# Moving the scaled inputs and their low parts from VectorE to GpSimd, and splitting halves 6 and 10 of the down projection, in an eight-core adapter and expert kernel

## The chip, the cores and the metric

The kernel runs on the 8 cores of one Trainium2 chip. Each core takes 8 of the 64 sequences, which are 256 tokens of 128 features, and does the whole computation for them; the cores exchange nothing, and all read the same weights. The metric is the device time of the slowest core in microseconds (us). All times here are in us unless marked ns.

## The reference, cut to what matters

Two residual stages are applied to x of shape (64, 32, 128). The first is a small adapter that is chosen by a language id, followed by a layer norm. The second is a mixture of eight experts and one shared expert, and all nine run on every token:

```python
x = x + _L0_cond_ref(x, itok_B_0_8, W1, b1, W2, b2, gamma, beta)   # adapter, layer norm
x = x + _L1_cond_ref(x, gates, shared_gate_prob, Wg, Wu, Wd, Sg, Su, Sd)

def _L1_cond_ref(...):
    g = jnp.einsum('bsd,edf->ebsf', h, Wg)
    u = jnp.einsum('bsd,edf->ebsf', h, Wu)
    expert_outs = jnp.einsum('ebsf,efd->ebsd', jax.nn.silu(g) * u, Wd)
    expert_output = jnp.einsum('be,ebsd->bsd', gating_probs, expert_outs)
    shared = jnp.einsum('bsf,fd->bsd', jax.nn.silu(h @ Sg) * (h @ Su), Sd)
    return (1.0 - sg) * expert_output + sg * shared
```

D is 128 and F is 512. The shared expert stands as ninth expert (number 8) in the kernel. The factor of an expert, which depends on the sequence alone, is multiplied into the input of its up projection.

## The kernel before, in words

**Start (up to about 13 us of the trace).** The adapter and the layer norm leave `x2T`, the second stage's input, as 128 features by 256 tokens. TensorE runs filler matmuls ahead and in between.

**Halves.** The nine experts are worked off in 18 halves g = 0 to 17; expert e has halves 2e and 2e+1, each of 256 of the 512 rows of F. For a half, `gate(g)` and `up(g)` each make two 128x256 products side by side in one PSUM bank; ScalarE takes silu of the gate bank (`silu_of`, L260), VectorE multiplies it with the up bank (`product`, L369) and leaves `h`, and `down_of(g)` adds the half's two products with the down weights into `down_ps`. TensorE's order is the written one (L553 to L569): step g is gate(g), up(g), then down_of(g-2).

**Plain and split products.** A plain product is one float32 matmul (L504, L515, L541), which the trace shows as two records. A split product (`three`, L493) is three float32r matmuls, high by high, low by high and high by low. Every gate and up from expert 1 on is split. Of the down projection the halves in the list `SPLIT` (L51) are split: 4, 5, 8, 9, 12 to 16.

**Making the parts.** A high part is a rounded copy made on ScalarE; a low part is the original less the high part, made on VectorE. For the gate and up weights these are `weight_high` (L262) and `weight_low` (L363); for the input of an expert's up projection, `input_high` (L266) and `input_low` (L359); for the down weights, `down_high` and `down_low` (L270, L379); for h, `h_high` and `h_low` (L275, L385). `scale_input` (L355) makes the scaled input `xs` of an expert on VectorE.

**Order of the work.** The queues of all engines are written by hand. Each step of VectorE's loop (L407) is: the product of half g, the low part of h of half g-1 if that half is split, and then, on the even half of an expert, the low part of the down weights, `input_low` of the next expert and `scale_input` of the one after; last, one half of the gate and up weights' low part of the expert two ahead. ScalarE's loop (L299) is laid out likewise. Between engines there are counting semaphores only. TensorE waits for `s_xslo` before the up of an expert's first half (L564), for `s_dlo` and `s_hlo` before a split down product (L526), and for `s_h` before gate(g), which reuses the bank of half g-3 (L556).

**GpSimd.** It sets up constants, computes `rstd` (L242) and has nothing after that.

Of the kernel before, what the change touches and what calls it, by code (L numbers as in the profile page):

```python
# [5 lines left out]
F32 = mybir.dt.float32  # L6
# [6 lines left out]
P = 128  # L13
# [6 lines left out]
def adapter_moe(nc, small, w2, tables, gate_up, down, outT):  # L20
# [23 lines left out]
    assert D == P and TT * P == N and B * S == N and CHUNK * 4 <= 2048 and HALVES == 2  # L44
    assert TAIL == 64 and B * E >= P - TAIL and TAIL + L <= P

    NP, NH = 3, 4
    LAG = 2
    WARM, FILL, FILL_COPY = 16, 8, 4

    SPLIT = [4, 5, 8, 9, 12, 13, 14, 15, 16]  # L51
    SPLIT_DOWN = sorted({g // HALVES for g in SPLIT})
    NS = 2

# [1 line left out]
    with ctx:  # L56
        def sb(name, shape, dt=F32):
            return ctx.enter_context(nc.sbuf_tensor(name, shape, dt))
# [4 lines left out]
        def sem(name):  # L63
            return ctx.enter_context(nc.semaphore(name))

        gu_raw = sb("gu_raw", [P, EX, 2, F])
        dn_raw = sb("dn_raw", [P, EX, F])
        gu_hi = sb("gu_hi", [P, EX - 1, 2, F], F32R)
        gu_lo = sb("gu_lo", [P, EX - 1, 2, F], F32R)

        at = [0, N, N + LA, N + LA + B * E, N + LA + B * E + KA, N + LA + B * E + KA + B, small.shape[1]]
        small_in = sb("small_in", [P, small.shape[1]])
# [89 lines left out]
        s_xs = sem("s_xs")  # L162
        s_xshi = sem("s_xshi")
        s_xslo = sem("s_xslo")
        s_whi = sem("s_whi")
        s_wlo = sem("s_wlo")
        s_dhi = sem("s_dhi")
# [58 lines left out]
        @block.gpsimd  # L226
        def _(pool):
            nc.gpsimd.memset(tables_in[:, :, :], 0.0).then_inc(s_zero_tab, 1)
            nc.gpsimd.iota(row_i[:, :], pattern=[[0, 1]], base=0, channel_multiplier=1).then_inc(s_row, 1)
            nc.gpsimd.memset(away[:, :, :], -FAR).then_inc(s_far, 1)  # L230
            pool.wait_ge(s_far, 1)
            kept = away[:, :, :].rearrange("p i c -> p (i c)")[:, 0:LA].rearrange("p (l a) -> p l a", a=A)
            nc.gpsimd.affine_select(out=kept, in_=kept, compare_op=ALU.not_equal, fill=0.0, base=0,
                                    pattern=[[-1, L], [0, A]], channel_multiplier=1).then_inc(s_away, 1)
            nc.gpsimd.memset(ident[:, :], 0.0).then_inc(s_zero, 1)
            pool.wait_ge(s_zero, 1)
            nc.gpsimd.affine_select(out=ident[:, :], in_=ident[:, :], compare_op=ALU.not_equal, fill=1.0, base=0,
                                    pattern=[[-1, P]], channel_multiplier=1).then_inc(s_ident, 1)
            nc.gpsimd.memset(neg_half[:, :], -0.5).then_inc(s_neg_half, 1)
            pool.wait_ge(s_neg_half, 1)  # L240
            pool.wait_ge(s_var, 1)
            nc.gpsimd.tensor_tensor(rstd[:, :], var_eps[:, :], neg_half[:, :], ALU.pow).then_inc(s_rstd, 1)  # L242

        @block.scalar
        def _(act):
            act.wait_ge(s_zero_tab, 1)
            act.dma_start(tables_in[0:L, :, :], tables).then_inc(s_tables, 16)
            act.wait_ge(s_neg_half, 1)
            nc.scalar.activation(warm[:, :], neg_half[:, 0:1], ACT.Silu)

            act.wait_ge(s_small, 16)
            for i, n in ((0, P), (2, TAIL)):
                act.wait_ge(s_hid_ps, i + 1)
                nc.scalar.activation(hid[0:n, i, :], hid_ps[i][0:n, 0:N], ACT.Relu, bias=b1_in[0:n, i:i + 1]).then_inc(s_hid, 1)

            def silu_of(g):
                act.wait_ge(s_gate, g + 1)
                if g >= NP:
                    act.wait_ge(s_h, g - NP + 1)
                nc.scalar.activation(silu[:, g % NP, :], gate_ps[g % NP][:, :], ACT.Silu).then_inc(s_silu, 1)  # L260

            def weight_high(e, m):  # L262
                act.wait_ge(s_gu[e], 16)
                nc.scalar.activation(gu_hi[:, e - 1, m, :], gu_raw[:, e, m, :], ACT.Copy).then_inc(s_whi, 1)  # L264

            def input_high(e):  # L266
                act.wait_ge(s_xs, e + 1)
                nc.scalar.activation(xs_hi[:, e, :], xs[:, e, :], ACT.Copy).then_inc(s_xshi, 1)

            def down_high(e):  # L270
                act.wait_ge(s_dn[e], 16)
                cols = split_cols(e)
                nc.scalar.activation(dn_hi[:, SPLIT_DOWN.index(e), cols], dn_raw[:, e, cols], ACT.Copy).then_inc(s_dhi, 1)

            def h_high(g):  # L275
                n = split_half(g)
                act.wait_ge(s_h, g + 1)
                if n >= NS:
                    act.wait_ge(s_down, SPLIT[n - NS] + 1)
                nc.scalar.activation(h_hi[:, n % NS, :], h[:, g % NH, :], ACT.Copy).then_inc(s_hhi, 1)  # L280

            weight_high(1, 0)
            act.wait_ge(s_gamma_ps, 1)
            nc.scalar.activation(gamma_tok[:, :, :].rearrange("p t d -> p (t d)"), gamma_ps[:, 0:TT * D],
                                 ACT.Copy).then_inc(s_gamma, 1)
            weight_high(1, 1)
            act.wait_ge(s_ident, 1)
            act.wait_ge(s_rstd, 1)
            nc.scalar.activation(diag[:, 1, :], ident[:, :], ACT.Copy, scale=rstd[:, 1:2]).then_inc(s_diag_act, 1)
            act.wait_ge(s_x2T_ps, 1)  # L290
            nc.scalar.activation(x2T[:, 0:P], x2T_ps[0][:, 0:P], ACT.Copy).then_inc(s_x2T, 1)
            act.wait_ge(s_x2T, TT)
            nc.scalar.activation(x2T_hi[:, :], x2T[:, :], ACT.Copy).then_inc(s_x2hi, 1)
            input_high(1)
            silu_of(0)
            silu_of(1)
            weight_high(2, 0)
            weight_high(2, 1)
            for g in range(2, G):  # L299
                if g == G - 1:  # L300
                    h_high(g - 1)
                silu_of(g)
                if split_half(g - 1) is not None and g < G - 1:
                    h_high(g - 1)
                e, half = divmod(g, HALVES)
                if half == 1 and e + 1 in SPLIT_DOWN:
                    down_high(e + 1)
                if half == 0 and e + 1 < EX:
                    input_high(e + 1)
                if e + 2 < EX:  # L310
                    weight_high(e + 2, half)

        @block.vector
        def _(dve):
# [47 lines left out]

            def weight_low(e, m):  # L363
                dve.wait_ge(s_whi, split_of(e, m))
                nc.vector.tensor_tensor(gu_lo[:, e - 1, m, :], gu_raw[:, e, m, :], gu_hi[:, e - 1, m, :].bitcast(F32),  # L365
                                        ALU.subtract).then_inc(s_wlo, 1)

            def product(g, cols, k=0):
# [38 lines left out]
            for g in range(2, G - 1):  # L407
                product_of(g)
                if split_half(g - 1) is not None:
                    h_low(g - 1)  # L410
                e, half = divmod(g, HALVES)
                if half == 0 and e in SPLIT_DOWN:
                    down_low(e)
                if half == 0 and e + 1 < EX:
                    input_low(e + 1)
                if half == 0 and e + 2 < EX:
                    scale_input(e + 2)
                if e + 2 < EX:
                    weight_low(e + 2, half)
            h_low(G - 2)  # L420
# [10 lines left out]
        def _(pe):  # L431
# [66 lines left out]
            def gate(g):  # L498
                e, half = divmod(g, HALVES)
                for k in range(PAIR):  # L500
                    f = slice((half * PAIR + k) * P, (half * PAIR + k + 1) * P)
                    ps = gate_ps[g % NP][:, k * N:(k + 1) * N]
                    if e == 0:
                        mm = nc.tensor.matmul(ps, gu_raw[:, e, 0, f], x2T[:, :], start=True, stop=True)  # L504
                    else:
                        mm = three(ps, gu_hi[:, e - 1, 0, f], gu_lo[:, e - 1, 0, f], x2T_hi[:, :], x2T_lo[:, :])
                mm.then_inc(s_gate, 1)

            def up(g):
                e, half = divmod(g, HALVES)  # L510
                for k in range(PAIR):
                    f = slice((half * PAIR + k) * P, (half * PAIR + k + 1) * P)
                    ps = up_bank(g, k)[:, k * N:(k + 1) * N]
                    if e == 0:
                        mm = nc.tensor.matmul(ps, gu_raw[:, e, 1, f], xs[:, e, :], start=True, stop=True)  # L515
                    else:
                        mm = three(ps, gu_hi[:, e - 1, 1, f], gu_lo[:, e - 1, 1, f], xs_hi[:, e, :], xs_lo[:, e, :])
                    if k == PAIR - 1 or g == G - 1:
                        mm.then_inc(s_up, 1)

# [32 lines left out]
            for g in range(2, G):  # L553
# [7 lines left out]
                gate(g)  # L561
                if half == 0:
                    pe.wait_ge(s_wlo, split_of(e, 1))
                    pe.wait_ge(s_xslo, e)  # L564
                up(g)
                if g >= LAG:
                    down_of(g - LAG)
# [53 lines left out]
```

## Time and profile before

| | us |
|---|---|
| three runs | 58.14, 58.24, 61.66 (median 58.24) |
| profiled execution | 58.09 |
| its span, slowest core (core 4) | 56.6 |
| spans of the eight cores | 55.5 to 56.6 |

| engine | busy us | share of the span |
|---|---|---|
| TensorE (PE) | 52.2 | 92% |
| VectorE (DVE) | 40.7 | 72% |
| ScalarE (ACT) | 32.7 | 58% |
| GpSimd (POOL) | 2.7 | 5% |

The span runs from the first to the last instruction of a core; the 1.5 us between span and time lie around it. A share is a mean over the whole span. The granted TensorE clock is 1.0 of full speed on all cores. Ends of TensorE's records are modelled, so its pace is read from start to start.

### The profile page before, as it was taken

To read this page: it belongs to the slowest core of one execution; us is meant where nothing else is said; L and a number is where in the kernel's file an instruction comes from. 1 tells how busy PE (TensorE), PEld (TensorE's weight loads), DVE (VectorE), ACT (ScalarE), POOL (GpSimd) and SP (SyncE) were. 2 spreads that over 40 slices of the span, in tenths; PEclk is the share of its full clock that TensorE was granted. 3 is DMA by queue.
4 is the path that set the end of the run, shared out by engine and by line. 5 is a ranking of instruction groups with operands and counts; after the bars stand their busy time and mean duration, and the time that the engine had idled before them with its cause. 6 is when DMAs were issued, how large, how long until landed. Compare 5 with 4: busy or idle time off the path is not lost.

```text
span 56.6 us, 1261 instructions; the slowest of 8 cores (55.5 to 56.6 us)
## 1 busy us (share of the span) xinstructions
PE 52.2 (92%) x367; PEld 47.7 (84%) x367; DVE 40.7 (72%) x87; ACT 32.7 (58%) x64; POOL 2.7 (5%) x12
## 2 busy tenths in 40 slices
PE   2998999999999999999999999999999999999900
PEld 2664799967899999999999999999999999997700
DVE  0204464679548998899899699899699999299130
ACT  0073081645874695675986855987939957734000
POOL 3720000400000000000000000000000000000000
PEclk9999999999999999999999999999999999999999
DMA  0499799998798999999400000000000000000002
GB/s 0 47 294 293 180 327 307 287 356 264 240 214 323 409 361 327 290 367 316 184 29 12 0 0 0 0 0 0 0 0 0 0 0 12 0 6 0 0 0 93
DMA packets 3050, 7.83 MB, mean 138 GB/s; under 512 B 346, under 2 KB 612, under 8 KB 3044
## 3 DMA queue, kind: packets, MB, share of 16 engines
q1 hardware_dynamic: 3024, 7.74, 45.7%
q8 instruction: 3, 0.05, 0.3%
q14 instruction: 3, 0.02, 0.1%
q10 hardware_dynamic: 20, 0.01, 0.1%
HBM read 7.62 MB, written 0.13 MB: 137 GB/s over the span
## 4 chain that ended last, share of the span: by engine, by line
PE 86%; DMA 7%; issue 1%; DVE 1%; DVEq 0%
PE down_ps L541 14%; PE gate_ps L494 7%; PE gate_ps L495 7%; PE gate_ps L496 7%; DMA small_in<-in_small 7%; PE up_ps L494 6%; PE up_ps L496 6%; PE up_ps L495 6%; PE down_ps L494 4%; PE down_ps L496 4%; PE down_ps L495 4%; PE gate_ps L504 3%; PE gate_ps L443 3%; PE up_ps L515 3%; PE gate_ps L436 2%; PE gate_ps L469 1%
## 5 line engine op out<-in xcount | busy, mean ns | idle before, releaser
L260 ACT ACTIVATE silu<-gate_ps 128x512 f32<-128x512 f32 x18 | 10.8, 598 | 9.0 <-PE gate_ps L496 8.6
L369 DVE TENSOR_TENSOR h<-up_ps,silu 128x512 f32<-128x512 f32 (+1 forms) x18 | 12.1, 673 | 4.5 <-ACT silu L260 2.9
L365 DVE TENSOR_TENSOR gu_lo<-gu_raw,gu_hi 128x512 fp32r<-128x512 f32 x16 | 10.9, 686 | 0.0
L494 PE MATMUL gate_ps<-x2T_hi,gu_hi 128*128 128x256 f32 x32 | 10.7, 334 | 0.0
L264 ACT ACTIVATE gu_hi<-gu_raw 128x512 fp32r<-128x512 f32 x16 | 9.8, 622 | 0.0
L541 PE MATMUL down_ps<-h,dn_raw 128*128 128x256 f32 x36 | 9.2, 379 | 0.0
L495 PE MATMUL gate_ps<-x2T_hi,gu_lo 128*128 128x256 f32 x32 | 9.0, 280 | 0.0
L496 PE MATMUL gate_ps<-x2T_lo,gu_hi 128*128 128x256 f32 x32 | 8.9, 279 | 0.0
L496 PE MATMUL up_ps<-xs_lo,gu_hi 128*128 128x256 f32 x31 | 8.7, 281 | 0.0
L494 PE MATMUL up_ps<-xs_hi,gu_hi 128*128 128x256 f32 x31 | 8.7, 281 | 0.0
L495 PE MATMUL up_ps<-xs_hi,gu_lo 128*128 128x256 f32 x31 | 8.7, 279 | 0.0
L541 PEld LDWEIGHTS down_ps<-h,dn_raw 128*128 128x128 f32 x36 | 6.2, 190 | 0.5
L495 PEld LDWEIGHTS gate_ps<-x2T_hi,gu_lo 128*128 128x128 f32 x32 | 6.1, 190 | 0.2
L494 PEld LDWEIGHTS gate_ps<-x2T_hi,gu_hi 128*128 128x128 f32 x32 | 6.1, 189 | 0.2
L436 PE MATMUL gate_ps<-const-bfloat16-1.0 128*128 128x256 bf16 x28 | 5.2, 354 | 1.1 <-PEq L573 1.1
L388 DVE TENSOR_TENSOR h_lo<-h,h_hi 128x512 fp32r<-128x512 f32 x9 | 6.1, 683 | 0.0
L280 ACT ACTIVATE h_hi<-h 128x512 fp32r<-128x512 f32 x9 | 5.6, 623 | 0.9 <-DVE h L369 0.9
L496 PEld LDWEIGHTS gate_ps<-x2T_lo,gu_hi 128*128 128x128 f32 x32 | 6.1, 189 | 0.0
L496 PEld LDWEIGHTS up_ps<-xs_lo,gu_hi 128*128 128x128 f32 x31 | 5.8, 188 | 0.0
L494 PEld LDWEIGHTS up_ps<-xs_hi,gu_hi 128*128 128x128 f32 x31 | 5.8, 188 | 0.0
L495 PEld LDWEIGHTS up_ps<-xs_hi,gu_lo 128*128 128x128 f32 x31 | 5.8, 188 | 0.0
L494 PE MATMUL down_ps<-h_hi,dn_hi 128*128 128x256 f32 x18 | 5.2, 290 | 0.0
(92 smaller groups left out, 77.5 us busy)
## 6 DMA issues: line engine op xcount, KB each, us to landing
gu_raw<-in_gate_up SPq DMA_DIRECT2D x9, 512.0 KB, 12.7
dn_raw<-in_down SPq DMA_DIRECT2D x9, 256.0 KB, 14.6
small_in<-in_small SPq DMA_DIRECT2D x1, 329.5 KB, 3.7
w_in<-in_w SPq DMA_DIRECT2D x1, 192.0 KB, 4.0
outT<-result SPq DMA_DIRECT2D x1, 128.0 KB, 1.8
tables_in<-in_tables ACTq DMA_DIRECT2D x1, 10.0 KB
```

The lines of the kernel that those rows point to most:

```text
L260: nc.scalar.activation(silu[:, g % NP, :], gate_ps[g % NP][:, :], ACT.Silu).then_inc(s_silu, 1)
L264: nc.scalar.activation(gu_hi[:, e - 1, m, :], gu_raw[:, e, m, :], ACT.Copy).then_inc(s_whi, 1)
L280: nc.scalar.activation(h_hi[:, n % NS, :], h[:, g % NH, :], ACT.Copy).then_inc(s_hhi, 1)
L365: nc.vector.tensor_tensor(gu_lo[:, e - 1, m, :], gu_raw[:, e, m, :], gu_hi[:, e - 1, m, :].bitcast(F32), ALU.subtract).then_inc(s_wlo, 1)
L369: nc.vector.tensor_tensor(h[:, g % NH, cols], up_bank(g, k)[:, cols], silu[:, g % NP, cols], ALU.mult).then_inc(s_h, 1)
L388: nc.vector.tensor_tensor(h_lo[:, n % NS, :], h[:, g % NH, :], h_hi[:, n % NS, :].bitcast(F32), ALU.subtract).then_inc(s_hlo, 1)
L436: nc.tensor.matmul(fill_ps[:, 0:N], filler[:, 0:P], filler, start=True, stop=True)
L443: nc.tensor.matmul(hid_ps[i][:, 0:N], small_in[:, N + i * P:N + (i + 1) * P], x_in, start=True, stop=False)
L494: nc.tensor.matmul(ps, a_hi, b_hi, start=first, stop=False)
L495: nc.tensor.matmul(ps, a_lo, b_hi, start=False, stop=False)
L496: return nc.tensor.matmul(ps, a_hi, b_lo, start=False, stop=last)
L541: mm = nc.tensor.matmul(down_ps[:, 0:N], dn_raw[:, e, d], h[:, g % NH, k * N:(k + 1) * N], start=g == 0 and k == 0, stop=g == G - 1 and k ...
```

## The change

- `scale_input` of experts 3 to 8 (6 operations) and `input_low` of experts 2 to 8 (7 operations) are made by GpSimd instead of VectorE. GpSimd goes through the steps g = 2 to 15: it waits for silu and up of half g, the same two semaphores for which VectorE's product of that half waits, and then makes `xs` of expert e+2 on an even half, or `xs_lo` of expert e+1 on an odd one. The low part also waits for ScalarE's high part. New semaphores carry the results to ScalarE and TensorE.
- `SPLIT` takes in halves 6 and 10. Each gets the high and low part of h (128x512) and of its half of the down weights (128x256), and its down product becomes six float32r matmuls in place of two float32 ones.
- The parts of the gate and up weights lie in 5 buffers that are used in turn instead of 8 of their own, with a wait of ScalarE on `s_up` for experts 6 to 8.

```diff
...
 
-    NP, NH = 3, 4
+    NP, NH, NW = 3, 4, 5
     LAG = 2
...
 
-    SPLIT = [4, 5, 8, 9, 12, 13, 14, 15, 16]
+    SPLIT = [4, 5, 6, 8, 9, 10, 12, 13, 14, 15, 16]
     SPLIT_DOWN = sorted({g // HALVES for g in SPLIT})
...
         dn_raw = sb("dn_raw", [P, EX, F])
-        gu_hi = sb("gu_hi", [P, EX - 1, 2, F], F32R)
-        gu_lo = sb("gu_lo", [P, EX - 1, 2, F], F32R)
+        gu_hi = sb("gu_hi", [P, NW, 2, F], F32R)
+        gu_lo = sb("gu_lo", [P, NW, 2, F], F32R)
 
...
             nc.gpsimd.tensor_tensor(rstd[:, :], var_eps[:, :], neg_half[:, :], ALU.pow).then_inc(s_rstd, 1)
+            pool.wait_ge(s_coef, 2)
+            pool.wait_ge(s_x2T, TT)
+            for g in range(2, G - 2):
+                e, half = divmod(g, HALVES)
+                pool.wait_ge(s_silu, g + 1)
+                pool.wait_ge(s_up, g + 1)
+                if half == 0 and e + 2 < EX:
+                    nc.gpsimd.tensor_tensor(by_batch(xs[:, e + 2, :]), by_batch(x2T[:, :]), each_token(coef[:, e + 2, :]),
+                                            ALU.mult).then_inc(s_xs_pool, 1)
+                elif half == 1:
+                    pool.wait_ge(s_xshi, e + 1)
+                    nc.gpsimd.tensor_tensor(xs_lo[:, e + 1, :], xs[:, e + 1, :], xs_hi[:, e + 1, :].bitcast(F32),
+                                            ALU.subtract).then_inc(s_xslo_pool, 1)
 
...
                 act.wait_ge(s_gu[e], 16)
-                nc.scalar.activation(gu_hi[:, e - 1, m, :], gu_raw[:, e, m, :], ACT.Copy).then_inc(s_whi, 1)
+                if e > NW:
+                    act.wait_ge(s_up, HALVES * (e - NW + 1))
+                nc.scalar.activation(gu_hi[:, e % NW, m, :], gu_raw[:, e, m, :], ACT.Copy).then_inc(s_whi, 1)
 
             def input_high(e):
-                act.wait_ge(s_xs, e + 1)
+                if e <= 2:
+                    act.wait_ge(s_xs, e + 1)
+                else:
+                    act.wait_ge(s_xs_pool, e - 2)
                 nc.scalar.activation(xs_hi[:, e, :], xs[:, e, :], ACT.Copy).then_inc(s_xshi, 1)
...
                 dve.wait_ge(s_whi, split_of(e, m))
-                nc.vector.tensor_tensor(gu_lo[:, e - 1, m, :], gu_raw[:, e, m, :], gu_hi[:, e - 1, m, :].bitcast(F32),
+                nc.vector.tensor_tensor(gu_lo[:, e % NW, m, :], gu_raw[:, e, m, :], gu_hi[:, e % NW, m, :].bitcast(F32),
                                         ALU.subtract).then_inc(s_wlo, 1)
...
                     down_low(e)
-                if half == 0 and e + 1 < EX:
-                    input_low(e + 1)
-                if half == 0 and e + 2 < EX:
-                    scale_input(e + 2)
                 if e + 2 < EX:
...
                     else:
-                        mm = three(ps, gu_hi[:, e - 1, 0, f], gu_lo[:, e - 1, 0, f], x2T_hi[:, :], x2T_lo[:, :])
+                        mm = three(ps, gu_hi[:, e % NW, 0, f], gu_lo[:, e % NW, 0, f], x2T_hi[:, :], x2T_lo[:, :])
                 mm.then_inc(s_gate, 1)
...
                     else:
-                        mm = three(ps, gu_hi[:, e - 1, 1, f], gu_lo[:, e - 1, 1, f], xs_hi[:, e, :], xs_lo[:, e, :])
+                        mm = three(ps, gu_hi[:, e % NW, 1, f], gu_lo[:, e % NW, 1, f], xs_hi[:, e, :], xs_lo[:, e, :])
                     if k == PAIR - 1 or g == G - 1:
...
                     pe.wait_ge(s_wlo, split_of(e, 1))
-                    pe.wait_ge(s_xslo, e)
+                    if e == 1:
+                        pe.wait_ge(s_xslo, 1)
+                    else:
+                        pe.wait_ge(s_xslo_pool, e - 1)
                 up(g)
```

VectorE, around halves 6 and 7. `h` is a product, `h_lo` a low part of h, `xs_lo` and `xs` the input's low part and scaled input, `gu_lo` and `dn_lo` the weights' low parts. Before:

```order
L369 TENSOR_TENSOR h<-up_ps,silu 128x512 [waits s_down,s_silu,s_up]
L388 TENSOR_TENSOR h_lo<-h,h_hi 128x512 [waits s_hhi]
L361 TENSOR_TENSOR xs_lo<-xs,xs_hi 128x256 [waits s_xshi]
L356 TENSOR_TENSOR xs<-x2T,coef 128x256
L365 TENSOR_TENSOR gu_lo<-gu_raw,gu_hi 128x512 [waits s_whi]
L369 TENSOR_TENSOR h<-up_ps,silu 128x512 [waits s_down,s_silu,s_up]
L365 TENSOR_TENSOR gu_lo<-gu_raw,gu_hi 128x512 [waits s_whi]
```

And changed:

```order
L389 TENSOR_TENSOR h<-up_ps,silu 128x512 [waits s_down,s_silu,s_up]
L408 TENSOR_TENSOR h_lo<-h,h_hi 128x512 [waits s_hhi]
L402 TENSOR_TENSOR dn_lo<-dn_raw,dn_hi 128x256 [waits s_dhi]
L385 TENSOR_TENSOR gu_lo<-gu_raw,gu_hi 128x512 [waits s_whi]
L389 TENSOR_TENSOR h<-up_ps,silu 128x512 [waits s_down,s_silu,s_up]
L408 TENSOR_TENSOR h_lo<-h,h_hi 128x512 [waits s_hhi]
L385 TENSOR_TENSOR gu_lo<-gu_raw,gu_hi 128x512 [waits s_whi]
```

The two 128x256 operations on the input are gone from the even half; a 128x256 low part of down weights and, one half later, a 128x512 low part of h have come.

GpSimd after its last operation of before, the first six of thirteen new ones:

```order
L244 TENSOR_TENSOR rstd<-var_eps,neg_half 128x2 [waits s_neg_half,s_var]
L252 TENSOR_TENSOR xs<-x2T,coef 128x256 [waits s_coef,s_x2T,s_silu,s_up]
L256 TENSOR_TENSOR xs_lo<-xs,xs_hi 128x256 [waits s_silu,s_up,s_xshi]
L252 TENSOR_TENSOR xs<-x2T,coef 128x256 [waits s_silu,s_up]
L256 TENSOR_TENSOR xs_lo<-xs,xs_hi 128x256 [waits s_silu,s_up,s_xshi]
L252 TENSOR_TENSOR xs<-x2T,coef 128x256 [waits s_silu,s_up]
L256 TENSOR_TENSOR xs_lo<-xs,xs_hi 128x256 [waits s_silu,s_up,s_xshi]
```

Each new operation waits for both silu and up of its half; nothing of this stream was there before.

The streams also change in length. In the built programs every wait is an instruction of its own. Counted so from 0 at the first instruction of VectorE's stream, the product of half 1 has number 60 before and after; the product of half 16 has number 189 before and 177 after; after the change number 188 is the wait ahead of the second part of the last half's product, and number 189 that part. GpSimd's stream grows from 30 to 80 instructions; its number 60 is the wait on `s_up` ahead of `xs_lo` of expert 6, made in half 11, and number 59 the wait on `s_silu` of that half. ScalarE's number 60 is the wait for the gate of half 5, before and after.

## Rows read from the trace of the kernel before

**Rows 1.** All waits of TensorE: engine, line, what for: us, times, longest.

```profile
PE gate_ps L436 <- PEq L573: 1.1, 1, 1.1
PE gate_ps L443 <- DMA small_in<-in_small: 0.2, 1, 0.2
```

**Rows 2.** Stretches from step to step (second gate matmuls): engines' busy us, clock.

```profile
27.96:30.08 2.12, 2.12 (x20) 2.12 (x19) 2.12 (x6) 1.94 (x5) 0.00 (x0) 1.00 0.09 34
30.08:32.34 2.26, 2.26 (x18) 2.16 (x17) 1.80 (x4) 1.71 (x4) 0.00 (x0) 1.00 0.03 7
```

**Rows 3.** Groups by line and shape: busy us, mean ns, idle before.

```profile
L388 DVE TENSOR_TENSOR h_lo<-h,h_hi 128x512 fp32r<-128x512 f32 x9 | 6.1, 683 | 0.0
L280 ACT ACTIVATE h_hi<-h 128x512 fp32r<-128x512 f32 x9 | 5.6, 623 | 0.9 <-DVE h L369 0.9
L356 DVE TENSOR_TENSOR xs<-x2T,coef 128x256 f32<-128x256 f32 x9 | 3.7, 419 | 0.1
```

**Rows 4.** Timeline of VectorE, halves 6 to 8: start, us, what.

```profile
27.39 0.69 DVE L369 TENSOR_TENSOR h<-up_ps,silu 128x512 f32<-128x512 f32 x1 [0.20 <-ACT silu L260]
27.99 0.68 DVE L388 TENSOR_TENSOR h_lo<-h,h_hi 128x512 fp32r<-128x512 f32 x1
...
29.26 0.69 DVE L365 TENSOR_TENSOR gu_lo<-gu_raw,gu_hi 128x512 fp32r<-128x512 f32 x1
29.87 0.68 DVE L369 TENSOR_TENSOR h<-up_ps,silu 128x512 f32<-128x512 f32 x1
...
31.62 0.69 DVE L369 TENSOR_TENSOR h<-up_ps,silu 128x512 f32<-128x512 f32 x1 [0.46 <-ACT silu L260]
```

**Rows 5.** Timeline of ScalarE, silu of halves 7 and 8.

```profile
28.73 0.60 ACT L260 ACTIVATE silu<-gate_ps 128x512 f32<-128x512 f32 x1 [0.18 <-PE gate_ps L496]
...
29.75 0.62 ACT L264 ACTIVATE gu_hi<-gu_raw 128x512 fp32r<-128x512 f32 x1
30.85 0.60 ACT L260 ACTIVATE silu<-gate_ps 128x512 f32<-128x512 f32 x1 [0.48 <-PE gate_ps L496]
```

**Rows 6.** Timeline of TensorE, first matmul of up(8).

```profile
30.54 0.28 PE L494 MATMUL up_ps<-xs_hi,gu_hi 128*128 128x256 f32 x1
```

**Rows 7.** Groups of GpSimd by line and shape.

```profile
L233 POOL TENSOR_SCALAR_AFFINE_SELECT away<-away 128x320 bf16<-128x320 bf16 x1 | 0.5, 519 | 0.1
L237 POOL TENSOR_SCALAR_AFFINE_SELECT ident<-ident 128x128 f32<-128x128 f32 x1 | 0.3, 292 | 0.2 <-POOL ident L235 0.2
```

**Rows 8.** Timeline, GpSimd's last operation and the VectorE operation that waits for it.

```profile
10.45 0.70 POOL L242 TENSOR_TENSOR rstd<-var_eps,neg_half 128x2 f32<-128x2 f32 x1 [7.31 <-DVE var_eps L345]
...
11.26 0.28 DVE L353 TENSOR_SCALAR diag<-ident,rstd 128x128 f32<-128x128 f32 x1 [0.28 <-POOL rstd L242]
```

**Rows 9.** Timeline of VectorE, products of halves 1 and 16, last low part.

```profile
17.16 0.69 DVE L369 TENSOR_TENSOR h<-up_ps,silu 128x512 f32<-128x512 f32 x1 [0.57 <-PE up_ps L515]
...
49.60 0.69 DVE L369 TENSOR_TENSOR h<-up_ps,silu 128x512 f32<-128x512 f32 x1 [1.18 <-ACT silu L260]
...
51.18 0.69 DVE L388 TENSOR_TENSOR h_lo<-h,h_hi 128x512 fp32r<-128x512 f32 x1
```

**Rows 10.** Timeline, matmuls of up(1), silu of half 16, TensorE's end.

```profile
14.76 1.89 PE L515 MATMUL up_ps<-xs,gu_raw 128*128 128x256 f32 x8
...
48.45 0.60 ACT L260 ACTIVATE silu<-gate_ps 128x512 f32<-128x512 f32 x1 [0.70 <-PE gate_ps L496]
...
50.84 0.28 PE L496 MATMUL spare_ps<-xs_lo,gu_hi 128*128 128x256 f32 x1
51.03 0.36 PE L494 MATMUL down_ps<-h_hi,dn_hi 128*128 128x256 f32 x1
...
52.01 0.36 PE L494 MATMUL down_ps<-h_hi,dn_hi 128*128 128x256 f32 x1
...
52.80 1.03 PE L541 MATMUL down_ps<-h,dn_raw 128*128 128x256 f32 x4
```

**Rows 11.** DMA queues and kinds: packets, MB, share of 16 engines.

```profile
q14 instruction: 3, 0.02, 0.1%
```

More of the change, by code:

```diff
@@ L164, in adapter_moe @@
         s_xslo = sem("s_xslo")
+        s_xs_pool = sem("s_xs_pool")
+        s_xslo_pool = sem("s_xslo_pool")
         s_whi = sem("s_whi")
```

## The prediction

> **What bounds the kernel now.** I read the waits of TensorE first. In the whole execution it waits 1.1 us for its first constant and 0.2 us for the first input, and nothing after that is listed [rows 1]. So from the first gate on TensorE sets the pace, at full clock. The steps have two lengths: with a split down product it takes 2.12 us from one second gate matmul to the next, with a plain one 2.26 [rows 2]. VectorE is the next limit. Around halves 6 and 7 it works without a break, and the product of half 7 starts at 29.87 although its silu ended at 28.73 + 0.60 = 29.33 [rows 4, 5]. Last I read the end of TensorE's timeline. There are two small stops there that the list of waits leaves out: the down product of half 15 starts at 51.03, 0.19 after the matmul before it where the pace is 0.12, and that of half 16 starts at 52.01, not 0.71 but 0.98 later [rows 10]. Both wait for low parts of h, and so for VectorE.
>
> **Two more split halves.** Halves 6 and 10 go from 2.26 to 2.12: 2 x 0.14 = 0.28 off TensorE, which waits for nothing there [rows 1, 2]. The new parts must be hidden. For each half ScalarE gets a high part of h (0.62 long, the next operation following after 0.52) and one of 256 weight columns, no longer than that; VectorE gets a low part of h (0.68) and one of 128x256, which has the shape of the scaled input (0.42) [rows 3]. On ScalarE the tight place is half 7: its last operation starts at 29.75; with the new one ahead it starts at 30.27 and is done at about 30.79, and the next silu starts at 30.85 [rows 5]. It just fits. On VectorE half 6 comes out even: following operations start 0.60 apart when 512 wide [rows 4] and, the records being 0.08 longer than that, 0.34 apart when 256 wide. From 27.39 on: product, low part of h, low part of down weights, weights' low part, 0.60 + 0.60 + 0.34 + 0.60, so to 29.53. Product 7 could start 0.17 after silu (as product 8 does, 31.62 after 30.85 + 0.60 [rows 4, 5]), at 29.50. So the low part of half 6 is made from 30.13 to about 30.8, ahead of its use after up(8), which begins at 30.54 and lasts 0.7. Cost nothing; without that cover VectorE would hold up the down products.
>
> **Thirteen operations move to GpSimd.** VectorE gives up 13 x 0.34 = 4.4 us of its pace and takes on 2 x (0.60 + 0.34) = 1.9. As TensorE waits for none of it, that alone moves nothing. What counts is the seven low parts on GpSimd, since each is queued right ahead of an up of TensorE, and all later matmuls stand behind it. In half 7 GpSimd may start at about 29.50, and TensorE wants the result for up(8) at 30.54 [rows 6], so 1.04 later; from the end of a VectorE record to the matmul that waits for it go 0.14 (51.18 + 0.69 = 51.87, then 52.01 [rows 9, 10]); GpSimd's end is seen by VectorE after 0.11 (10.45 + 0.70, then 11.26 [rows 8]). The operation may take 0.90 in three of the seven (those with a split down product between) and 1.04 in the other four.
>
> How long it takes no row shows. The lower bound: GpSimd's one-input operations cost (519 - 292)/(320 - 128) = 1.18 ns per element and 140 ns besides [rows 7], so 0.44 for 256 elements, if a second input were free. If it cost as much again, 0.74. Its only two-input operation took 0.70 for two elements, but computes a power [rows 8]. I take 0.65, nearest to the one with two inputs, and keep 0.44 to 0.74; all of it fits in 0.90. The Trainium skill ("GPSIMD Engine Reference", section "Elementwise — side-by-side cycle accounting") gives 4497 ns for 2048 elements against 2293 on VectorE; in proportion that is an estimate of 0.56, and the sum would be the same.
>
> **The late products.** Product 16 does not start 0.17 after its silu (48.45 + 0.60 = 49.05) but at 49.60, 0.38 later than the rule, with VectorE idle for 1.18 [rows 9, 10]. Product 1 is late likewise: up(1) ends at 14.76 + 1.89 = 16.65, and it starts at 17.16, after 0.51 [rows 9, 10]. Their places in VectorE's stream are 60 and 189, about 128 apart, and the trace has three small instruction transfers on one queue, 0.02 MB in all [rows 11]. I read this as a crossing from one block of instructions to the next, at numbers 60 and 188, which costs about 0.38 where the engine has nothing queued. In the changed stream product 16 is number 177, and 188 falls between the two parts of the last product. There VectorE is busy for 0.34 more with the first part, and TensorE reaches the second only after two further matmuls of down(17). So product 16 starts 0.38 earlier, and down(15) follows up(17) at the pace: 0.12 after 50.84, so 50.96. Down(16) comes at 51.67 (its low part: high part started by 50.1, done 50.7, low part 50.81 to 51.50), the last down at 52.38, not 52.80 [rows 10]. That is 0.42. "Runtime: NRT & Kernel Launch" in the Trainium skill (section "Instruction fetch mechanics") says that crossing a block costs one small bump that is mostly hidden; by that rule alone there is nothing to win here and the sum is 57.9, but the rows show a late product at both places.
>
> The same crossing now exists on GpSimd. Number 60 of its longer stream lies behind the wait for silu of half 11, so `xs_lo` of expert 6 would start 0.38 late: 0.38 + 0.65 against 0.90 is 0.13 too long. I charge 0.15. ScalarE's number 60 is the same wait as before.
>
> **Edits at nothing.** The five weight buffers: for expert 6 the new wait asks for up(3), whose work is five steps back by then. TensorE's `s_xslo_pool` is the same kind of wait as the one replaced.
>
> **Sum.** 58.09 (profiled execution) - 0.28 - 0.42 + 0.15 = 57.54, so 57.5. The profiled execution lies 0.15 under the median of the runs shown. Chance 0.50, between 57.2 (GpSimd at 0.44, no charge, all gains a little larger) and 57.8.
>
> **Rivals.**
>
> *The late product stays* (0.20): it is tied to something else, or shows up at product 17 where TensorE waits. Against it speak the two places at that distance; for it, that the cause is inferred. Then the end gives nothing: 57.5 + 0.42 = 57.9.
>
> *GpSimd and VectorE take turns* (0.15): GpSimd runs freely beside a product, whose one operand comes from PSUM, but not beside the low parts, which read two tensors of SBUF. Nothing in this trace shows both at work. With 0.65 to 0.74 and a start 0.05 to 0.1 after the product, VectorE's next operation is held 0.1 to 0.24, and in halves 7 and 11, where it has no time to spare, the next operation of GpSimd waits that long: 0.24 + 0.74 against 0.90 is 0.1 in the first and, with the crossing, 0.45 in the second. 57.6 to 58.1. "SBUF — State Buffer" in the Trainium skill (section Who interferes with whom) states just this: a VectorE instruction with two SBUF inputs and a GpSimd instruction that reads SBUF lock each other out.
>
> *GpSimd too slow for TensorE* (0.13; slower than before): if the operation needs over 0.90, each of the low parts stops TensorE ahead of an up, with 0.08 more for the matmul that restarts (0.20 in place of 0.12). At 1.25, three times VectorE's 0.42 [rows 3], that is 3 x 0.35 + 4 x 0.21 + 7 x 0.08 = 2.45, and 0.38 at the crossing: 58.09 - 0.70 + 2.83 = 60.2. The gains are eaten up from about 0.97 on, and 2% are passed from about 1.15 on. No row excludes it; the slope of rows 7 speaks against it.
>
> **How the numbers follow.** The likeliest case gives 57.5. The range goes from 57.2 to 58.5, which takes in the late product that stays, the taking of turns and the mild end of the slow GpSimd; what lies outside is most of that rival and a gain beyond all terms (0.02). 2%, about what a measurement of this kernel can tell from no change, is 1.2 us: faster than 57.1 needs gains that I cannot name (0.04); slower than 59.4 needs GpSimd at over 1.15 (0.09); within 2% 0.87.
>
> **What would show it.** Steps 6 and 10 at 2.12. The mean of GpSimd's 128x256 operations between 0.44 and 0.74. No wait of TensorE before an up, save about 0.1 to 0.2 at up(12), where GpSimd's operation starts late. Product 16 at 0.17 after its silu, and the last three down products following each other at the pace. If VectorE's low parts of h grow beyond 0.68, or start later than the operation before them allows, the engines take turns. Wrong would be: stops of 0.2 or more ahead of up(4), up(6), up(8); or product 16 as late as before.

## The result, and the profile after

The changed kernel takes 57.76 us (median of 9 runs, 57.61 to 64.15) against 58.23 for the kernel before: 0.9914 of it, 95% interval 0.989 to 0.9938. Its profiled execution took 57.61, that of before 58.09; the sum was 57.54. Some executions are some per cent slower, most of them at a lower granted clock on some cores (0.88 on two in the one of 64.15); ratios, and the times of the experiments, are of the others. The page of the changed kernel, engines' busy times and the queue of [rows 11]:

```profile
PE 52.0 (93%) x371; PEld 48.1 (86%) x371; DVE 39.9 (71%) x78; ACT 34.4 (61%) x68; POOL 12.2 (22%) x25
q14 instruction: 4, 0.03, 0.2%
```

GpSimd's 9.5 us more (2.7 before) are the thirteen operations. They are read in the groups by shape (busy, mean ns | idle before), with VectorE's low parts of h beside them, which were 683 ns in [rows 3]:

```profile
L408 DVE TENSOR_TENSOR h_lo<-h,h_hi 128x512 fp32r<-128x512 f32 x11 | 8.1, 732 | 0.0
L256 POOL TENSOR_TENSOR xs_lo<-xs,xs_hi 128x256 fp32r<-128x256 f32 x7 | 5.4, 775 | 12.8 <-ACT silu L275 12.8
L252 POOL TENSOR_TENSOR xs<-x2T,coef 128x256 f32<-128x256 f32 x6 | 4.1, 686 | 14.3 <-PE up_ps L512 8.3 <-ACT silu L275 5.9
```

**A sharper ruler.** From the start of VectorE's first product to the start of the result, the eight cores of a profiled execution agree within 0.04 us, before and changed (within 0.08 in the experiments, one core of e4 aside). This *stretch* is used for all kernels below. VectorE's timeline has both ends (start, us, what, [idle before]), TensorE's the second matmul of gate(17). Before (core 4):

```profile
15.89 0.69 DVE L369 TENSOR_TENSOR h<-up_ps,silu 128x512 f32<-128x512 f32 x1 [0.94 <-PE up_ps L515]
49.68 0.28 PE L495 MATMUL gate_ps<-x2T_hi,gu_lo 128*128 128x256 f32 x1
53.93 0.42 DVE L428 TENSOR_TENSOR result<-down_ps,x2T 128x256 f32<-128x256 f32 x1 [1.40 <-PE down_ps L541]
```

And changed (core 1):

```profile
15.91 0.69 DVE L389 TENSOR_TENSOR h<-up_ps,silu 128x512 f32<-128x512 f32 x1 [0.94 <-PE up_ps L531]
49.59 0.28 PE L511 MATMUL gate_ps<-x2T_hi,gu_lo 128*128 128x256 f32 x1
53.44 0.42 DVE L444 TENSOR_TENSOR result<-down_ps,x2T 128x256 f32<-128x256 f32 x1 [1.28 <-PE down_ps L557]
```

The stretch went from 38.05 (mean of the cores) to 37.53: 0.52 less. From that matmul of gate(17) on it is 4.25 before and 3.85 now, so 0.40 came at the end; ahead of it 33.79 and 33.68, so only 0.11 in the middle.

**The middle.** Steps 4, 8 and 12 between second gate matmuls, in the table of stretches, on core 1 (length, then busy us of PE, PEld, DVE, ACT, POOL, clock, DMA share, GB/s); the second answers to the second row of [rows 2]:

```profile
21.16:23.55 2.39, 2.39 (x18) 2.24 (x17) 1.79 (x4) 1.68 (x4) 1.09 (x2) 1.00 0.98 315
30.09:32.23 2.14, 2.14 (x20) 2.14 (x19) 2.03 (x4) 2.14 (x5) 0.82 (x2) 1.00 0.00 0
38.76:40.91 2.15, 2.15 (x21) 2.15 (x19) 2.04 (x4) 2.15 (x5) 0.49 (x2) 1.00 0.00 0
```

As means of the eight cores, steps 8 and 12, where down(6) and down(10) now are split, fell from 2.26 to 2.15 each. Step 4 grew from 2.28 to 2.37, and step 16 from 2.12 to 2.15; no other step changed by more than 0.02. The clock is full in all three.

**The end.** Silu 16, product 16, and TensorE where up(17) ends and down(15) begins, where down(16) begins, and at its last matmuls, which answer to [rows 9, 10]:

```profile
48.33 0.60 ACT L275 ACTIVATE silu<-gate_ps 128x512 f32<-128x512 f32 x1 [0.70 <-PE gate_ps L512]
49.10 0.69 DVE L389 TENSOR_TENSOR h<-up_ps,silu 128x512 f32<-128x512 f32 x1 [0.73 <-ACT silu L275]
...
50.75 0.28 PE L512 MATMUL spare_ps<-xs_lo,gu_hi 128*128 128x256 f32 x1
50.87 0.28 PE L510 MATMUL down_ps<-h_hi,dn_hi 128*128 128x256 f32 x1
...
51.59 0.28 PE L510 MATMUL down_ps<-h_hi,dn_hi 128*128 128x256 f32 x1
...
52.30 1.03 PE L557 MATMUL down_ps<-h,dn_raw 128*128 128x256 f32 x4
```

Product 16 starts 0.17 after its silu (48.33 + 0.60 = 48.93) and no longer 0.55. Both stops ahead of the last split down products are gone: down(15) starts 0.12 after the matmul before it in place of 0.19, and down(16) 0.72 after down(15) in place of 0.98.

**Step 4.** What VectorE, GpSimd and TensorE do in steps 2 to 4, each from its timeline:

```profile
18.13 1.71 DVE L385 TENSOR_TENSOR gu_lo<-gu_raw,gu_hi 128x512 fp32r<-128x512 f32 x2
20.36 0.68 DVE L385 TENSOR_TENSOR gu_lo<-gu_raw,gu_hi 128x512 fp32r<-128x512 f32 x1
...
18.25 1.03 POOL L252 TENSOR_TENSOR xs<-x2T,coef 128x256 f32<-128x256 f32 x1 [7.09 <-PE up_ps L512]
20.64 0.99 POOL L256 TENSOR_TENSOR xs_lo<-xs,xs_hi 128x256 fp32r<-128x256 f32 x1 [1.36 <-ACT silu L275]
22.88 0.62 POOL L252 TENSOR_TENSOR xs<-x2T,coef 128x256 f32<-128x256 f32 x1 [1.24 <-PE up_ps L512]
25.32 0.74 POOL L256 TENSOR_TENSOR xs_lo<-xs,xs_hi 128x256 fp32r<-128x256 f32 x1 [1.82 <-ACT silu L275]
...
21.64 0.28 PE L512 MATMUL gate_ps<-x2T_lo,gu_hi 128*128 128x256 f32 x1
21.78 0.35 PE L510 MATMUL up_ps<-xs_hi,gu_hi 128*128 128x256 f32 x1
21.98 0.28 PE L511 MATMUL up_ps<-xs_hi,gu_lo 128*128 128x256 f32 x1
```

From its third operation on GpSimd takes 0.62 for a scaled input and 0.74 for a low part. Its first two take 1.03 and 0.99, and the pair of low parts on VectorE beside the first takes 1.71. The second ends at 21.63; 0.15 later, at 21.78, up(4) begins. It costs TensorE 0.02 ahead of up(4) and, at the second matmul (0.20 in place of 0.12), 0.08 more: 0.1, what step 4 grew by.

### The profile page after: what moved, and what is told of

It reads as the page before. It is cut to its first block, busy times and chain, and to the rows that moved or that the text cites. A ratio compares the mean times of both kernels' runs of the same rounds, so it can differ in the third digit from the quotient of the medians.

```text
span 56.0 us, 1323 instructions; the slowest of 8 cores (54.7 to 56.0 us)
## 1 busy us (share of the span) xinstructions
PE 52.0 (93%) x371; PEld 48.1 (86%) x371; DVE 39.9 (71%) x78; ACT 34.4 (61%) x68; POOL 12.2 (22%) x25
## 4 chain that ended last, share of the span: by engine, by line
PE 93%; DVE 1%; issue 1%; DVEq 0%
PE down_ps L557 11%; PE gate_ps L452 9%; PE up_ps L510 7%; PE gate_ps L510 7%; PE gate_ps L511 7%; PE gate_ps L512 7%; PE up_ps L512 7%; PE up_ps L511 6%; PE down_ps L512 5%; PE down_ps L510 5%; PE down_ps L511 5%; PE gate_ps L520 4%; PE up_ps L531 3%; PE gate_ps L459 3%; PE gate_ps L485 1%; PE up_ps L485 1%
## 5 line engine op out<-in xcount | busy, mean ns | idle before, releaser
L256 POOL TENSOR_TENSOR xs_lo<-xs,xs_hi 128x256 fp32r<-128x256 f32 x7 | 5.4, 775 | 12.8 <-ACT silu L275 12.8
L408 DVE TENSOR_TENSOR h_lo<-h,h_hi 128x512 fp32r<-128x512 f32 x11 | 8.1, 732 | 0.0
L252 POOL TENSOR_TENSOR xs<-x2T,coef 128x256 f32<-128x256 f32 x6 | 4.1, 686 | 14.3 <-PE up_ps L512 8.3
L557 PE MATMUL down_ps<-h,dn_raw 128*128 128x256 f32 x28 | 7.2, 379 | 0.0
L300 ACT ACTIVATE h_hi<-h 128x512 fp32r<-128x512 f32 x11 | 6.9, 623 | 0.5 <-DVE h L389 0.5
L512 PE MATMUL down_ps<-h_lo,dn_hi 128*128 128x256 f32 x22 | 6.2, 283 | 0.0
L511 PE MATMUL down_ps<-h_hi,dn_lo 128*128 128x256 f32 x22 | 6.2, 282 | 0.0
L510 PE MATMUL down_ps<-h_hi,dn_hi 128*128 128x256 f32 x22 | 6.2, 282 | 0.0
```

Source lines behind the costliest of these rows:

```text
L256: nc.gpsimd.tensor_tensor(xs_lo[:, e + 1, :], xs[:, e + 1, :], xs_hi[:, e + 1, :].bitcast(F32), ALU.subtract).then_inc(s_xslo_pool, 1)
L408: nc.vector.tensor_tensor(h_lo[:, n % NS, :], h[:, g % NH, :], h_hi[:, n % NS, :].bitcast(F32), ALU.subtract).then_inc(s_hlo, 1)
L510: nc.tensor.matmul(ps, a_hi, b_hi, start=first, stop=False)
L511: nc.tensor.matmul(ps, a_lo, b_hi, start=False, stop=False)
L512: return nc.tensor.matmul(ps, a_hi, b_lo, start=False, stop=last)
L557: mm = nc.tensor.matmul(down_ps[:, 0:N], dn_raw[:, e, d], h[:, g % NH, k * N:(k + 1) * N], start=g == 0 and k == 0, stop=g == G - 1 and k ...
```

## The experiments

What had to be told apart: whether the end came from VectorE's crossing from one block of instructions to the next, where GpSimd's crossing lies and what it costs, what made step 4 longer, and what each half of the change does alone. Times are medians of several runs unless said otherwise; ratios are to the kernel before in the same session.

**e1: only VectorE's count moved, in the kernel before.** Four waits that are fulfilled already stand behind product 1, so product 16 has number 193 in place of 189.

```diff
+            for _ in range(4):
+                dve.wait_ge(s_row, 1)
```

> The kernel before, with four waits that are long fulfilled put into VectorE's stream after the product of half 1. Product 16 moves from number 189 to 193, so that number 188 falls ahead of the low part of h of half 14, where VectorE has work queued. Theory A, product 16 was late because it stood at a crossing between two blocks of the instruction stream: it starts 0.17 after its silu, the stops ahead of down(15) and down(16) go, and the time falls by 0.42, from 58.23 to 57.8. Rival B, the lateness belongs to the work of half 16: it stays 0.5 behind its silu and the time stays at 58.2.

Measured: 57.75, ratio 0.9935 (0.9905 to 0.9964); stretch 37.68, 0.37 less than before. VectorE's timeline:

```profile
49.41 0.69 DVE L369 TENSOR_TENSOR h<-up_ps,silu 128x512 f32<-128x512 f32 x1 [0.81 <-ACT silu L260]
```

It starts 0.17 after silu on every core. Instructions that do nothing, added to VectorE's stream, made the kernel faster: the place in the stream was the cause. Four waits alone give 0.37 of the 0.52 that the whole change gives.

**e2: the crossing put back into the changed kernel.** Twelve fulfilled waits behind products 2 to 5 give product 16 number 189 again.

```diff
+                for _ in range(3 if g < 6 else 0):
+                    dve.wait_ge(s_row, 1)
```

> The changed kernel, with three long fulfilled waits behind each of VectorE's products 2 to 5. Product 16 is number 189 again, as in the kernel before. Theory A: it starts 0.5 to 0.55 after its silu, TensorE stops ahead of down(15) and down(16), and the time rises by 0.4, from 57.76 to 58.15. Rival B (the gain at the end comes from VectorE having less to do): product 16 stays at 0.17 and the time at 57.8.

Measured: 58.26, ratio 1.0029 (1.0005 to 1.0054); stretch 37.92, 0.39 more than the changed kernel. Timelines of VectorE and TensorE:

```profile
49.53 0.69 DVE L389 TENSOR_TENSOR h<-up_ps,silu 128x512 f32<-128x512 f32 x1 [1.10 <-ACT silu L275]
...
51.64 0.28 PE L514 MATMUL down_ps<-h_lo,dn_hi 128*128 128x256 f32 x1
51.94 0.36 PE L512 MATMUL down_ps<-h_hi,dn_hi 128*128 128x256 f32 x1
```

Product 16 is 0.54 to 0.55 after its silu again, and the stop ahead of down(16) is back (0.30 where the pace is 0.12). Both directions give the same 0.37 to 0.39.

That the place is the edge of a block of instructions, as the prediction took it, is supported by the instruction queue of [rows 11]. One 8 KB transfer on it follows VectorE's instruction number 188 by 0.64 to 0.70 on most cores (by 0.94 at most) and moves with it: on the cores shown it starts at 50.20 before, 48.34 in e1, 50.10 here. As it comes after the delay, the delay is no wait for that transfer; what it consists of stays open.

**e3: VectorE keeps the first scaled input and the first low part**, and GpSimd starts in step 4.

```diff
-            for g in range(2, G - 2):
+            for g in range(4, G - 2):
...
+                if g == 2:
+                    input_low(2)
+                    scale_input(3)
...
```

> The changed kernel, but the scaled input of expert 3 and the low part of expert 2's input stay on VectorE, in step 2; GpSimd begins with step 4. Theory C, GpSimd's first two operations (1.03 and 0.99 instead of 0.62 and 0.74) were held up by VectorE's subtractions with two operands in SBUF, and so up(4) stopped: the stop of 0.11 at up(4) goes, all 128x256 operations of GpSimd last 0.62 to 0.74, time 57.65. Rival D, GpSimd's first operations are slow because they are the first of their kind there: the first two, now in steps 4 and 5, last about 1.0 as well, and up(6) stops instead.

Measured: 57.67, ratio 0.9935 (0.9908 to 0.9961); stretch 37.44. Timelines of VectorE and GpSimd:

```profile
17.77 1.29 DVE L385 TENSOR_TENSOR gu_lo<-gu_raw,gu_hi 128x512 fp32r<-128x512 f32 x2
...
22.53 0.62 POOL L252 TENSOR_TENSOR xs<-x2T,coef 128x256 f32<-128x256 f32 x1 [11.71 <-ACT silu L275]
24.87 0.74 POOL L256 TENSOR_TENSOR xs_lo<-xs,xs_hi 128x256 fp32r<-128x256 f32 x1 [1.73 <-ACT silu L275]
```

GpSimd's first two operations are not slow for being first; they were slow for what VectorE did beside them. Without that overlap the pair takes 1.29, step 4 is back at 2.28, and 0.09 is won. The weights' DMA is not the cause: in the changed kernel GpSimd's third operation takes 0.62 in a stretch in which the DMA engines are 0.98 busy (step 4 above).

**e4: GpSimd's count moved by four** fulfilled waits ahead of its loop.

```diff
+            for _ in range(4):
+                pool.wait_ge(s_neg_half, 1)
```

> The changed kernel, with four long fulfilled waits in GpSimd's stream ahead of its loop. In the changed kernel the scaled input in step 12 starts 0.54 after its silu where the others of its kind start 0.20 to 0.21 after theirs; its waits are numbers 63 and 64. Theory A for GpSimd: the crossing moves on to the low part of step 11, which then starts 0.6 instead of 0.27 after its silu; it ends about 0.33 later and up(12) stops for 0.3: time 58.05. Rival: the lateness in step 12 has another cause, stays there, and the time stays at 57.8.

Measured: 58.10, ratio 1.0002 (0.9975 to 1.0029); stretch 37.86 on seven cores, 0.33 more. (On the eighth, core 5, it is 39.11: ScalarE waited 3.24 for weights there, and up(4) stopped for 1.1.) One operation of the changed kernel's GpSimd timeline starts late, the `xs` of step 12, 0.54 after its silu where the others take 0.20; no step shows a stop for it:

```profile
38.40 0.74 POOL L256 TENSOR_TENSOR xs_lo<-xs,xs_hi 128x256 fp32r<-128x256 f32 x1 [1.58 <-ACT silu L275]
40.80 0.62 POOL L252 TENSOR_TENSOR xs<-x2T,coef 128x256 f32<-128x256 f32 x1 [1.66 <-ACT silu L275]
```

In e4 the late one is the `xs_lo` of step 11, and up(12) starts 0.39 after the matmul before it:

```profile
38.86 0.74 POOL L258 TENSOR_TENSOR xs_lo<-xs,xs_hi 128x256 fp32r<-128x256 f32 x1 [1.91 <-ACT silu L277]
40.84 0.62 POOL L254 TENSOR_TENSOR xs<-x2T,coef 128x256 f32<-128x256 f32 x1 [1.25 <-PE up_ps L514]
...
39.74 0.36 PE L512 MATMUL up_ps<-xs_hi,gu_hi 128*128 128x256 f32 x1
```

The crossing on GpSimd is real, and at the low part it costs 0.33. The traces hold the waits too, and show its place: number 64, the wait on `s_up`, still comes at its time (40.35 in the changed kernel, in step 12; 38.35 in e4, in step 11), and number 65 is late. In the changed kernel that is `xs` itself, at 40.80; in e4 it is the next wait, at 38.75, 0.40 later where the waits otherwise follow each other after 0.06. That is five further than predicted. Here too an 8 KB transfer on the instruction queue follows, 0.64 and 0.68 later, at 41.44 and 39.43: in the changed kernel it is the one more than before, four in place of three.

**e5: the split alone.** `SPLIT` and the buffers of the change; `xs` and `xs_lo` stay on VectorE.

```diff
...
-            for g in range(2, G - 2):
...
+                if half == 0 and e + 1 < EX:
+                    input_low(e + 1)
+                if half == 0 and e + 2 < EX:
+                    scale_input(e + 2)
...
```

> Halves 6 and 10 split and five weight buffers, as in the changed kernel, but the scaled inputs and their low parts stay on VectorE, as before. Product 16 is number 197, so its lateness should be gone here too. From VectorE's first product to the result the kernel before takes 38.05, the changed one 37.53. Theory E, VectorE has no room for the new parts: the low part of h of half 6 ends about 0.4 too late and down(6) stops TensorE, and likewise down(10): 38.05 - 0.28 - 0.40 + 0.75 = 38.1, time 58.2. Theory F, the room is there without GpSimd: 37.4, faster than the changed kernel, time 57.6.

Measured: 58.32, ratio 1.0043 (1.0017 to 1.0069); stretch 38.28, although product 16 is early here too (0.17). VectorE's low part of h(6), and TensorE ahead of down(6):

```profile
30.75 0.68 DVE L390 TENSOR_TENSOR h_lo<-h,h_hi 128x512 fp32r<-128x512 f32 x1
...
31.08 0.28 PE L498 MATMUL up_ps<-xs_lo,gu_hi 128*128 128x256 f32 x1
31.59 0.36 PE L496 MATMUL down_ps<-h_hi,dn_hi 128*128 128x256 f32 x1 [0.23 <-DVE h_lo L390]
```

The low part ends at 31.43, and down(6) starts 0.51 after the matmul before it (0.12 is the pace), down(10) 0.49. Steps 8 and 12 become 2.57, 0.3 longer than unsplit. VectorE has no room for the two splits; GpSimd's help makes it.

**e6: the move alone**, with its five weight buffers.

```diff
-    SPLIT = [4, 5, 6, 8, 9, 10, 12, 13, 14, 15, 16]
+    SPLIT = [4, 5, 8, 9, 12, 13, 14, 15, 16]
```

> The changed kernel with the old list of split halves: only the move to GpSimd and the weight buffers. Product 16 is number 169. If the two split halves are worth 0.28, the move costs 0.15 in stops ahead of ups, and the shorter stream gives 0.39 at the end: from product 0 to the result 38.05 - 0.39 + 0.15 = 37.81, time 58.0. If moving work off VectorE were a gain in itself: below 37.6.

Measured: 58.12, ratio 1.0003 (0.9977 to 1.0029); stretch 37.83, 0.30 more than the changed kernel: what the two splits give. Product 16 is at 0.17, so here too the end is won, 0.41; 0.18 of it is lost again ahead of gate(17), in steps 4, 8, 12 and 16, half of that in step 4 (2.37). In the stretch the move still gains 0.22, which the ratio does not tell from nothing.

**e7: one more read by GpSimd.** Behind each of its operations a product of `x2T` with itself goes into a scratch buffer.

```diff
...
+                if g > 2:
+                    pool.wait_ge(s_extra, g - 2)
...
+                nc.gpsimd.tensor_tensor(scratch[:, 0:N], x2T[:, :], x2T[:, :], ALU.mult).then_inc(s_extra, 1)
```

> The changed kernel, with one more GpSimd operation behind each step's (a 128x256 product that reads SBUF twice and goes to a tile nobody uses). It runs when VectorE makes low parts. Theory G, the two engines take turns at reading: the VectorE operation behind each product grows from 0.68 to up to 1.3, VectorE has over 1 us more per expert than it has time, and TensorE waits: 1 to 3 us longer from product 0 to the result. Rival H, they run beside each other: VectorE's means stay at 0.68 to 0.73 and 37.5 stays.

Measured: 58.82 in one run; stretch 38.50, 0.97 more, just under the range expected. VectorE's and GpSimd's timelines:

```profile
25.92 0.83 DVE L413 TENSOR_TENSOR h_lo<-h,h_hi 128x512 fp32r<-128x512 f32 x1
26.67 1.10 DVE L390 TENSOR_TENSOR gu_lo<-gu_raw,gu_hi 128x512 fp32r<-128x512 f32 x1
28.29 1.12 DVE L413 TENSOR_TENSOR h_lo<-h,h_hi 128x512 fp32r<-128x512 f32 x1
...
26.17 1.06 POOL L262 TENSOR_TENSOR scratch<-x2T 128x256 f32<-128x256 f32 x1
28.25 0.61 POOL L262 TENSOR_TENSOR scratch<-x2T 128x256 f32<-128x256 f32 x1
```

**e8: the same with a fill of 768 columns**, which reads nothing.

```diff
...
+                nc.gpsimd.memset(scratch[:, :], 0.0).then_inc(s_extra, 1)
```

> As the kernel with the extra read, but the additional GpSimd operation only writes (a fill of 128x768, about 0.7 long). If only reads of SBUF take turns: VectorE's means and 37.5 stay as in the changed kernel. If any GpSimd work beside VectorE's low parts holds them up: as slow as with the extra read.

Measured: 57.96 in one run (a second took 63.69); stretch 37.73, 0.20 more. Both engines at the second of the two places:

```profile
28.10 0.68 DVE L413 TENSOR_TENSOR h_lo<-h,h_hi 128x512 fp32r<-128x512 f32 x1
...
28.15 0.74 POOL L262 MEMSET scratch<- 128x768 f32 x1
```

A fill beside it leaves VectorE's low part at 0.68; a read stretches it to 1.12. And it is a taking of turns, not a sharing: the read at 28.25 runs its full 0.61 and holds `h_lo` for 0.44, while the one at 26.17 waits for an `h_lo` that runs until 26.75 and then holds `gu_lo`. The 0.20 is another thing: the added wait on `s_extra` makes GpSimd's low parts start 0.32 to 0.33 after silu in place of 0.26, and within up(8), up(12) and up(16) the second matmul follows the first after 0.19, where the pace is 0.12.

**e9 and e10: the changed kernel and the kernel of e3 once more**, side by side in five rounds.

> The changed kernel as it is, beside the next one on one chip. All theories: 57.6 to 57.8 us, 0.991 to 0.993 of the kernel before; from the first product of VectorE to the start of the result 37.53 us, step 4 2.39 us.

> The kernel of e3 a second time: VectorE makes the first scaled input and the first low part, GpSimd starts one step later. Theory C (the first two operations of GpSimd and VectorE's low parts hold each other up in steps 2 and 3): 37.44 us from the first product to the start of the result, 0.09 us under the changed kernel, so 0.998 of it, which five rounds may just not tell apart. Rival (the stop at the fourth up product comes from elsewhere): 37.53 us, equal to the changed kernel.

Measured: 57.71, ratio 0.9943 (0.9908 to 0.9978), stretch 37.53; and 57.66, ratio 0.993 (0.9898 to 0.9961), stretch 37.43. The kernel of e3 is ahead by 0.1 in the stretch on all cores both times; the times alone don't tell it from the changed kernel, but tell both from the kernel before.

## Why it came out so, step by step

- **The two splits, 0.28**: steps 8 and 12 came out at 2.15, not 2.12, and gave 0.11 each, 0.23; with the move already there the splits are worth 0.30 (e6). The prediction's last part calls them steps 6 and 10, after the halves; they are the steps in which down(6) and down(10) stand. The cover named, VectorE relieved, was needed: without it the splits cost 0.3 each (e5).
- **The late product, 0.42**: the mechanism was right, a crossing that is tied to the place in the stream (e1, e2); the term measured 0.37 to 0.40. So the first rival, that it stays, fell. The Trainium skill ("Runtime: NRT & Kernel Launch", section "Instruction fetch mechanics") has such a crossing mostly hidden. That holds for VectorE's number 188 in the changed kernel, where its first part of the last product ends at 51.70 and the second starts at 51.73, but not where the crossing stands behind a wait that TensorE's next work hangs on: there it cost 0.37 to 0.40 (product 16) and 0.33 (e4).
- **GpSimd's operation, 0.65**: 0.62 for a scaled input and 0.74 for a low part, undisturbed. The seven that count are the low parts, at the upper end of what was weighed (0.44 to 0.74); that the slope came so near owes something to luck, as its two rows in [rows 7] differ in type (bf16 and f32). The room of 0.90 sufficed; the rival of a GpSimd too slow fell. The estimate from "GPSIMD Engine Reference" in the Trainium skill (section "Elementwise — side-by-side cycle accounting"), 0.56, was under both.
- **GpSimd's crossing, 0.15: this step failed.** The number was taken over from VectorE's 60; the traces show it at 65. There it falls on a scaled input, costs nothing that a step shows, and the stop foretold at up(12) did not come. On the low part of step 11, where the prediction had it, e4 puts its price at 0.33, twice the charge.
- **The start of GpSimd's work, charged nothing: this step failed too.** The turns of the second rival happened. Where GpSimd starts beside the product, from step 4 on, they cost little: the low part of h beside the end of a GpSimd low part is 0.77 in place of 0.68. In steps 2 and 3 VectorE was behind with weights' low parts, so the first two operations fell beside those: 0.1 at up(4) (e3). The rival had placed the harm in halves 7 and 11. "SBUF — State Buffer" in the Trainium skill (section "Who interferes with whom") states the lock between a VectorE instruction with two SBUF inputs and a GpSimd read, and that a mere write is free of it; e7 and e8 agree, 1.12 against 0.68.
- **The low parts of halves 7, 11 and 15** were said to fit without a stop, with GpSimd starting 0.17 after silu; it starts 0.26 after. They come in time for the first matmul of up(8), up(12) and up(16), but the second follows after 0.13 to 0.15 in place of 0.12: 0.02 to 0.03 each. With GpSimd's start 0.06 later still it follows after 0.19 (e8), so this goes with how short ahead the low part comes.
- **The five weight buffers, at nothing**: no wait of ScalarE on `s_up` shows ahead of a weights' high part, but no run has the buffers alone.

So that 57.54 lies so near to 57.61 is partly luck, two misses that cancel: 0.15 charged at a place where nothing is lost, and about 0.17 lost (0.1 and three times 0.02 to 0.03, the latter in steps 8, 12 and 16) where nothing was charged. It remains open why GpSimd's crossing is at 65 and VectorE's at 60 and 188.

## What to carry to other kernels

A product that is late behind a wait for no visible reason may stand at a crossing of instruction blocks: move it by a few fulfilled waits and see whether the delay moves along. Before crediting a gain to the work that was moved, see what the changed length of the stream gives by itself. Work given to GpSimd cost little here where each operation started beside a VectorE instruction with one input from SBUF, the product, and 0.1 where it met the low parts; follow what VectorE really does at that moment in the first steps, where it is behind, and not only in the steady ones. A move that the time does not tell from nothing (e6) and a split that loses (e5) may belong together: the one makes the room that the other uses.

## What was not expected of the hardware

- The same crossing is seen on GpSimd as on VectorE: 0.54 against 0.20 after silu, one operation of thirteen, and it went with the count of instructions (e4). On both engines a transfer of 8 KB on the instruction queue follows the late instruction, by 0.64 to 0.70 on most cores.
- Each wait that is fulfilled already, but stands behind the one that releases GpSimd, delays the start: 0.20 for a scaled input, 0.26 to 0.27 for a low part, which has one wait more, and 0.32 to 0.33 with one more still (e8). That is some 0.06 a wait, and the last of them took up(8), up(12) and up(16) from 0.14 to 0.19.
